# Conditional residual layers on one core: the engines' programs written straight into the program, without a Block

## The edit

The five decorated bodies become plain functions, and they are called one after the other, without a Block. The bodies themselves are the same.

```diff
-        block = ctx.enter_context(nc.Block())
-
-        @block.sync
-        def _(sp):
+        def sync_program(sp):
...
-        @block.gpsimd
-        def _(pool):
+        def gpsimd_program(pool):
...
-        @block.tensor
-        def _(pe):
+        def tensor_program(pe):
...
-        @block.vector
-        def _(dve):
+        def vector_program(dve):
...
-        @block.scalar
-        def _(act):
+        def scalar_program(act):
...
             act.wait_ge(x_out_last, 16 * GROUP)
+
+        sync_program(nc.sync)
+        scalar_program(nc.scalar)
+        gpsimd_program(nc.gpsimd)
+        vector_program(nc.vector)
+        tensor_program(nc.tensor)
```

## The program it belongs to

```python
# x: (64, 128, 2048) float32; 64 indices for each of two weight tables
def _L0_cond_ref(x, subjects, weights):      # weights (32, 128, 128)
    w = weights[subjects]
    return jnp.einsum('bct,bcd->bdt', x, w)

def _L1_cond_ref(x, condition, weights):     # weights (16, 128, 128)
    W = weights[condition]
    return jnp.einsum('bct,bcd->bdt', x, W)

x = x + _L0_cond_ref(x, itok_B_0_30, L0_cond_weights)
x = x + _L1_cond_ref(x, itok_B_0_15, L1_cond_weights)
return x
```

## The kernel as it stood

| what | value |
|---|---|
| time, median of 3 runs | 325.42 us (325.25 to 325.55) |
| time of the profiled execution | 325.3 us |
| its span | 323.6 us |
| bytes moved, mean rate over the span | 137.39 MB, 425 GB/s |
| PE busy, DVE busy | 256.3 us (79%), 176.3 us (54%) |
| line 242's semaphore instructions on SP, ACT, DVE and PE | start at 0.7 us |
| first DMA issue of SyncE | 0.78 us |
| last store issued by ScalarE | 313.26 us |
| last DMA packets moving | about 322.3 us |

### Profiler output for the unedited kernel

One profiled execution on the slowest core, in us unless ns is written; L12 is line 12 of the kernel. 1 busy time (PEld: TensorE's weight loads), 2 busy tenths in 40 slices (PEclk: granted clock), 3 DMA queues, 4 the chain that ended last, 5 costly groups with the idle time before them and its releaser, 6 DMA issues.

```text
span 323.6 us, 2013 instructions
## 1 busy us (share of the span) xinstructions
PE 256.3 (79%) x642; PEld 117.3 (36%) x643; DVE 176.3 (54%) x195; POOL 17.9 (6%) x72
## 2 busy tenths in 40 slices
PE   0069998999895988969499696968969697698950
PEld 0034443444342433424244242424424243243420
DVE  2507775767573663647457274753737566165750
POOL 0010010100000000001000000000000000000000
PEclk9999999999998997999989799997979999699995
DMA  7999999999999999999999999999999999999996
GB/s 304 462 409 446 450 393 409 431 454 422 421 450 429 417 450 438 409 446 454 397 446 454 397 446 454 409 438 450 425 421 450 429 417 450 438 409 450 450 385 280
DMA packets 5332, 137.39 MB, mean 425 GB/s; under 512 B 593, under 2 KB 594, under 8 KB 594
## 3 DMA queue, kind: packets, MB, share of 16 engines
q1 hardware_dynamic: 2592, 70.26, 50.8%
q10 hardware_dynamic: 2738, 67.11, 48.1%
HBM read 70.26 MB, written 67.11 MB: 425 GB/s over the span
## 4 chain that ended last, share of the span: by engine, by line
DMA 61%; PE 33%; DVE 2%; issue 1%; SPq 0%
PE ps_x L145 31%; DMA out<-xs 31%; DMA xs<-x 31%; PE ps_ab L131 2%; DVE xs L188 2%; SPq L82 0%; SPq L80 0%
## 5 line engine op out<-in xcount | busy, mean ns | idle before, releaser
L145 PE MATMUL ps_x<-xs,m 128*128 128x512 f32 x512 | 245.7, 625 | 30.5 <-DMA xs<-x 30.5
L188 DVE TENSOR_TENSOR xs<-ps_x,xs 128x1024 f32<-128x1024 f32 x128 | 156.7, 1224 | 125.7 <-PE ps_x L145 125.7
L145 PEld LDWEIGHTS ps_x<-xs,m 128*128 128x128 f32 x512 | 97.7, 201 | 133.4 <-issue 88.8
L131 PE MATMUL ps_ab<-w_sb,aT 128*128 x130 | 27.2, 291 | 25.1 <-POOL aT L104 17.1
L131 PEld LDWEIGHTS ps_ab<-w_sb,aT 128*128 128x128 f32 x130 | 23.8, 193 | 60.1 <-issue 60.1
L104 POOL COPY aT<-w0T_sb 128x128 f32 x65 | 17.2, 293 | 282.5 <-DVE m L182 267.4
L182 DVE TENSOR_TENSOR m<-ps_ab,ident 128x128 f32<-128x128 f32 x65 | 18.2, 280 | 2.9 <-PE ps_ab L131 2.9
L177 DVE TENSOR_TENSOR w0T_sb<-ident,w0T_sb 128x4096 f32<-128x4096 f32 x1 | 4.4, 4424 | 2.5 <-DMA w0T_sb<-w 2.5
L177 DVE TENSOR_TENSOR w_sb<-ident,w_sb 128x2048 f32<-128x2048 f32 x1 | 2.3, 2291 | 5.8 <-DMA w_sb<-w 5.8
L95 POOL TENSOR_SCALAR_AFFINE_SELECT ident<-ident 128x128 f32<-128x128 f32 x1 | 0.3, 292 | 0.2 <-POOL ident L93 0.2
L93 POOL MEMSET ident<- 128x128 f32 x1 | 0.2, 204 | 0.3 <-POOLq L242 0.3
## 6 DMA issues: line engine op xcount, KB each, us to landing
xs<-x SPq DMA_DIRECT2D x16, 4096.0 KB, 26.6
out<-xs ACTq DMA_DIRECT2D x15, 4096.0 KB, 33.1
out<-xs ACTq DMA_DIRECT2D x4, 1024.0 KB, 11.6
w0T_sb<-w SPq DMA_DIRECT2D x1, 2048.0 KB, 9.4
w_sb<-w SPq DMA_DIRECT2D x1, 1024.0 KB, 4.9
idx_sb<-idx ACTq DMA_DIRECT2D x1, 0.7 KB
```

The costliest lines, as they stand in the source:

```text
L131: return nc.tensor.matmul(ps_ab[:, k % 2, 0:C], aT[:, k % GROUP, :], w1_sb[:, bass.ds(condition, 1), :].rearrange("c a d -> c (a d)"), sta ...
L145: last = nc.tensor.matmul(ps_x[:, h, n * BANK:(n + 1) * BANK], m[:, s % 2, :], xs[:, s, col:col + BANK], start=True, stop=True)
L188: return nc.vector.tensor_tensor(xh, ps_x[:, h, :], xh, ALU.add)
```

## Measured

The edit hardly moved the run time (-0.23%).

The kernel after the change takes 324.75 us (median of 11 runs, 324.59 to 324.99), against 325.48 us for the kernel before (11 runs, 325.25 to 326.56). The ratio is 0.9977 with a 95% interval of 0.9969 to 0.9984: 0.73 us less by the medians, and 0.5 to 1.0 us less by the interval.

The account below looks back on a forecast made before the run. The prediction took the kernel to be bound by its DMA transfers, with only the two ends left to gain: 325.42 - 0.4 (end) - 0.05 (start) = 324.97 us, rounded to 325.0, range 324.3 to 325.6 us.

Parts of the forecast that it names:

- The transfers bound the kernel and stayed as they were: Between the two ends: DMA engines at nine tenths or more, so the 16 loads and the stores should run as before.
- At the end, 0.4 us for the branch and the barrier: Behind ScalarE's last wait: without the branch and the closing barrier, 0.3 to 0.45 us saved, 0.4 in the sum.
- the drains of the other engines cost nothing: Near the end: drains such as VectorE's of 1.1 us at 312.2 us lie under the stores and save nothing.
- The time from the last data to the passing of ScalarE's wait: At the end: the time from the last packets until ScalarE's wait passes stays as it was.
- At the start, 0.05 us for a branch into the body: Before SyncE's first load, in a gap of 0.29 us: the branch is worth 0 to 0.1 us, 0.05 in the sum.
- The time beyond the span taken as fixed: After the last recorded instruction: the 1.8 us the time holds beyond the span got no term in the sum.
- a way to a faster time: Ending with one wait also shortens the 1.8 us beyond the span: 324.5 us or less; faster by over 0.2%, chance 0.27.
- The likeliest case, a change within 0.2%: Whole kernel: the time changes by no more than 0.2% either way, chance 0.64.
- The way to a slower time, gaps for the fetching of instructions: At the loops' turns: one 1 us fetch gap in the chain gives about 326.2 us; slower by over 0.2%, chance 0.09.

## Afterwards

### Why the prediction was right in its range and short in its sum

**The main cause.** The change made the kernel 0.73 us faster (ratio 0.9977, 0.9969 to 0.9984) mainly because the closing barrier of all engines is gone, and it acts at two places. In the span, ScalarE's branch out of the Block and the barrier stood between the landing of the last store and the end: 0.48 us before, 0.06 us after. Beyond the span, the time that the metric holds after the last recorded instruction fell from 1.75 to 1.40 us. With the barrier alone put back, and no branches, the kernel took 325.36 us, 0.61 us over the kernel after, with the same 1.75 us beyond the span as before the change. The 0.11 us that are left to the kernel before are the branch's at most, and noise isn't excluded (ratio 0.9994, 0.9985 to 1.0002). The second part needs GpSimd alone: with GpSimd waiting for the last store beside ScalarE, and no barrier, it was 1.79 us.

**The transfers bound the kernel and stayed as they were: right.** The prediction said that the engines' programs between the two ends would cost and give nothing. DMA was at nine tenths or more of nearly every slice in both traces, at a mean of 425 GB/s in both.

**At the end, 0.4 us for the branch and the barrier: right.** The step read ScalarE's branch at 323.2 us and the barrier's last instruction ending at 323.6. The traces give 0.48 - 0.06 = 0.42 us. Of it, 0.26 us is the barrier's (0.32 us behind the last landing with the barrier alone, less 0.06) and 0.16 us the branch's, by one trace each. That the drains of the other engines cost nothing was right too: with the barrier put back, VectorE's of 1.1 us started at 313.9 us and TensorE's of 2.1 us at 311.6 us, and both were over 8 us before the last landing. The time from the last data to the passing of ScalarE's wait stayed too, as predicted: the last data packet started 0.78 us before the landing in both traces, at 322.30 us before and 322.52 us after. (The 322.3 us given for the last packets before the change is the start of that packet, which took 0.31 us.)

**At the start, 0.05 us for a branch into the body: too much.** The first load is issued at 0.78 us in both traces. The step gave the branch a share of a gap of 0.29 us; the whole gap stayed, and no branch is recorded in it in either trace.

**The time beyond the span taken as fixed: the step that failed.** The sum held no term for the 1.8 us that the metric holds beyond the span, and the prediction named a shortening of it only as a way to a faster time. It measured 0.35 us, nearly as much as the step that was counted. The mechanism was found by making engines end late without any barrier. With SyncE, GpSimd, VectorE and TensorE all waiting for the last store, the barrier's own time in the span was gone and still 1.76 us stood beyond it. With one engine late beside ScalarE, it was 1.79 us for GpSimd, 1.54 for TensorE, 1.43 for VectorE and 1.39 for SyncE. So something that is not recorded follows the engines' programs, and it takes 0.35 to 0.39 us longer when GpSimd ends late; that is hidden when GpSimd ends early, as it does after the change. Reckoned from the end of GpSimd's own last instruction in the trace, the mean time beyond comes to 1.84 us before the change and 1.84 with the barrier put back, 1.80 with all engines late and 1.81 with GpSimd alone: nearly one number, wherever the other engines stand (the place of the instruction is from one trace each). Whether that is work of GpSimd's own or its place in an unrecorded hand-over from engine to engine is open; no run here separates the two. GpSimd's last work in the kernel after, from the timeline (start us, duration us):

```profile
301.97 0.30 POOL L101 COPY aT<-w0T_sb 128x128 f32 x1 [10.66 <-DVE m L177]
```

It is done at 302.3 us, 21 us before ScalarE's last wait. Before the change, the closing barrier held GpSimd back until 323.5 us, and the unseen part came behind that.

The Trainium skill's page "Runtime: NRT & Kernel Launch", section "The ~15µs preamble/postamble breakdown", says that the runtime places an end sequence behind each kernel: a wait for all engines to be done, a reset of semaphores on each engine, and the re-arming of the DMA rings. The runs agree that something follows the program: 1.40 to 1.79 us of the metric lie behind the last recorded instruction. The page gives the three stages 1.5, 1.5 and 2 us, 5 us in all, so this time can hold only a part of them; that it is this sequence, and where in it GpSimd is slow, no trace here can show.

**The sum.** Predicted were 0.45 us less, 325.0 us; measured 0.73 us less, 324.75 us. In terms: 0.42 in place of 0.4, 0.00 in place of 0.05, and 0.35 in place of nothing, together 0.77 us by the traces, against 0.73 by the medians. The range of 324.3 to 325.6 us held it, with 0.4 us of the fall foreseen as a step and the other 0.35 only as a chance. The likeliest case, a change within 0.2%, did not quite hold: it is 0.23%, with an interval of 0.16 to 0.31% that contains the bound.

**The way to a slower time, gaps for the fetching of instructions: not borne out, and mis-priced.** The prediction said that one gap of 1 us in the chain, from the fetching of instructions where the loops turn, would give about 326.2 us. (By its own sum 1 us more is 326.0.) No gap of that kind shows: TensorE's loop turns at 80.6 us in the trace after, where the chain has no gap, and the page counts one packet on each of the two instruction queues before and after. Gaps of about 1 us do stand in the chain, but at another place, behind a register load and not at the loop's turn, and they change from kernel to kernel. The chain of the kernel after (start us, duration us, what):

```profile
67.72 0.19 issue
...
84.09 31.37 DMA out<-xs
...
115.47 27.23 DMA xs<-x
```

and the chain of the kernel in which all engines end late:

```profile
67.50 1.97 issue
...
87.35 28.18 DMA out<-xs
...
115.55 26.74 DMA xs<-x
```

The second has a gap 1.8 us longer and, behind it, a stretch of eight matmuls that took 5.13 us where 3.44 was usual; its store is issued 3.3 us later. What TensorE's sequencer does ahead of this gap is line 122: it loads the next four weight indices from SBUF into registers (operation, count, ns, start us), first in the kernel after, then with all engines late:

```profile
L122 PEldq TENSOR_LOAD <-idx_sb x1: 2238/2238/2238, 65.5 to 65.5; - x1
```

```profile
L122 PEldq TENSOR_LOAD <-idx_sb x1: 4026/4026/4026, 65.3 to 65.3; - x1
```

The load ends at 67.75 us in the first and at 69.32 us in the second, and the next matmuls start 0.16 us behind it in both, so the gap is the rest of a load that outlasts the matmuls already under way. Why it took 2.2 us once and 4.0 us the other time is open. The slow matmuls behind it ran at a lower granted clock (stretch us, its length, PE busy, clock):

```profile
67.50:69.50 2.00, 0.03 (x2) 1.00 1.06 459
69.50:73.20 3.70, 3.70 (x7) 0.54 0.98 425
```

TensorE was granted the full clock while it stood idle in the gap, and for most of the 3.7 us behind it the lower of its two levels, 1.2 GHz.

Yet the next load of a group starts at 115.55 us against 115.47, since the store took 3.2 us less. In the eight traces this store was issued anywhere from 83.9 to 87.6 us and landed at 115.3 to 115.6 us in seven of them; in the kernel with the barrier put back it was issued at 84.2 us and landed at 116.7. The page has the DMA engines at nine tenths or more in every slice of that stretch. The likely reason, argued and not tested, is that a store which comes later finds less queued ahead of it. At this place, gaps on the chain were absorbed while the DMA engines had work; a chain of waits through a saturated resource prices them far too high. The same holds for the small gains: TensorE waited for nothing seen ("issue") ahead of line 131's matmuls, line 127 after, for 7.9 us in the trace before and 4.8 us in the trace after, and no earlier end of the stores came of it (323.08 us before, 323.30 after).

### What to carry to other kernels

Price a closing barrier at two places: in the span, from the landing of the last store to the last instruction, and beyond the span, where what follows each engine's program is hidden only for engines that end early. Let one engine wait for the last stores, let it not be GpSimd, and let GpSimd and TensorE run out of their programs as early as they can; a wait at the end of VectorE or SyncE cost nothing here (0.02 us more and 0.01 us less beyond the span). And when the metric is longer than the span, put the difference into the sum as a term of its own and compare it run by run: within one kernel it scattered by at most 0.14 us, where the times of the kernel before scattered by 1.5 us.

### What the runs showed of the hardware that wasn't expected

- The time beyond the span depends on which engine ends late: 1.40 us with ScalarE alone, 1.39 with SyncE beside it, 1.43 with VectorE, 1.54 with TensorE, 1.79 with GpSimd, 1.76 with all. What happens there stays open, as nothing of it is recorded.
- The bodies of a Block cost nothing at the start: 0.78 us to the first load with the Block and without it, and no branch recorded there.
- A barrier whose last engine arrives at 323.2 us is through at 323.4 us, and nothing of the 2.1 us drain of TensorE or the 1.1 us drain of VectorE is in it when those engines have arrived earlier.
- With the DMA engines busy throughout, a store issued 3.3 us later in the chain (87.35 against 84.09 us) landed within 0.1 us of the same time (115.53 against 115.46).
- TensorE's load of four indices from SBUF into registers took 2.2 us in one kernel and 4.0 us in another at the same place of the same loop, and the matmuls waited for it.
